# A four-layer residual kernel with a re-ordered prologue, an earlier LoRA split and a last batch whose neighbours TensorE sums

**Trace summary.** How to read it: one execution, slowest core, us unless ns; L and a number is a source line. 1 busy time by engine, 2 the same in 40 slices (tenths; PEclk the granted TensorE clock), 3 DMA queues, 4 the chain that set the end, 5 groups by cost and what they waited for, 6 DMA issues and landing times.

```text
span 309.1 us, 4914 instructions
## 1 busy us (share of the span) xinstructions
PE 275.8 (89%) x1322; PEld 210.8 (68%) x1330; DVE 232.0 (75%) x362; ACT 173.2 (56%) x293; POOL 195.9 (63%) x157
## 2 busy tenths in 40 slices
PE   5876967889898999899989998999999999999960
PEld 1333555578676887788768876887788876888840
DVE  4672669796959975897679777977797869874366
ACT  1226354945585577746775568556945594465220
POOL 2221036586259955997399839993899469935632
PEclk9767799999999999999999999999999999999995
DMA  7799252030023016300830064006400530012023
GB/s 232 293 250 397 65 119 68 1 74 13 0 75 97 1 61 164 102 2 1 219 106 0 0 188 135 0 0 170 137 16 0 158 98 0 0 71 68 0 102 104
DMA packets 15923, 27.71 MB, mean 90 GB/s; under 512 B 4786, under 2 KB 9266, under 8 KB 15650
## 3 DMA queue, kind: packets, MB, share of 16 engines
q1 hardware_dynamic: 15186, 27.26, 29.6%
q10 hardware_dynamic: 720, 0.24, 0.3%
HBM read 19.10 MB, written 4.19 MB: 75 GB/s over the span
## 4 chain that ended last, share of the span: by engine, by line
PE 62%; DVE 18%; ACT 9%; issue 7%; DMA 2%; DVEq 1%; SPq 0%; ACTq 0%
PE rb L331 7%; PE rb L333 7%; PE rb L332 7%; PE ob L331 6%; PE ob L332 6%; PE ob L333 6%; PE xb L331 4%; PE xb L333 3%; PE xb L332 3%; DVE lb L966 3%; DVE w_sum L987 3%; ACT xb L630 3%; PE tb L473 3%; PE ob L342 2%; PE tb L447 2%
## 5 line engine op out<-in xcount | busy, mean ns | idle before, releaser
L699 ACT ACTIVATE hid_hi<-rb 128x512 fp32r<-128x512 f32 x64 | 38.1, 597 | 62.3 <-PE rb L333 62.2
L1167 POOL TENSOR_TENSOR wi_lo<-w_sum,wi_hi 128x512 fp32r<-128x512 f32 x32 | 40.8, 1295 | 45.5 <-ACT wi_hi L706 45.5
L993 DVE SCALAR_TENSOR_TENSOR hid_lo<-rb,hid_hi 128x512 fp32r<-128x512 f32 x64 | 43.8, 685 | 26.4 <-ACT hid_hi L699 26.3
L1167 POOL TENSOR_TENSOR wo_lo<-w_sum,wo_hi 128x512 fp32r<-128x512 f32 x32 | 48.2, 1527 | 24.1 <-ACT wo_hi L706 24.1
L331 PE MATMUL ob<-hid_hi,wo_hi 128*128 128x512 f32 x128 | 52.3, 408 | 1.7 <-DVE hid_lo L993 1.0
L331 PE MATMUL rb<-x_hi,wi_hi 128*128 128x512 f32 x128 | 50.3, 393 | 2.2 <-POOL wi_lo L1167 1.3
L332 PE MATMUL ob<-hid_lo,wo_hi 128*128 128x512 f32 x128 | 50.2, 392 | 0.0
L333 PE MATMUL ob<-hid_hi,wo_lo 128*128 128x512 f32 x128 | 50.0, 391 | 0.0
L332 PE MATMUL rb<-x_lo,wi_hi 128*128 128x512 f32 x128 | 50.0, 390 | 0.0
L333 PE MATMUL rb<-x_hi,wi_lo 128*128 128x512 f32 x128 | 49.9, 390 | 0.0
L331 PEld LDWEIGHTS ob<-hid_hi,wo_hi 128*128 128x128 f32 x128 | 24.1, 188 | 8.6 <-issue 2.7
(11 more groups left out here) (154 smaller groups left out, 553.5 us busy)
## 6 DMA issues: line engine op xcount, KB each, us to landing
scratch<-xT_dram SPq DMA_DIRECT2D x8, 512.0 KB, 6.3
xn<-xn_dram SPq DMA_DIRECT2D x8, 512.0 KB, 4.1
x_next<-x SPq DMA_DIRECT2D x16, 224.0 KB, 2.6
out_dram<-scratch SPq DMA_DIRECT2D x7, 512.0 KB, 2.6
la_raw<-la_expert_dram SPq DMA_DIRECT2D x8, 320.0 KB, 4.0
lb_raw<-lb_expert_dram SPq DMA_DIRECT2D x8, 320.0 KB, 5.0
wc_raw<-wc_dram SPq DMA_DIRECT2D x8, 256.0 KB, 2.6
wi<-wi_dram SPq DMA_DIRECT2D x1, 1024.0 KB, 8.7
```

The costliest lines, as they stand in the source:

```text
L699: act.activation(hid_hi[:, k % 2, :], rb[k % 2][:, :], ACT.Relu).then_inc(s["hid_hi_done"], 1)
L993: v.scalar_tensor_tensor(out=hid_lo[:, k % 2, :], in0=rb[k % 2][:, :], scalar=0.0, in1=hid_hi[:, k % 2, :].bitcast(F32), op0=ALU.max, op1= ...
L1167: pool.tensor_tensor(wfold(FOLDS[i], "lo"), w_sum[:, i % WS, :], wfold(FOLDS[i], "hi").bitcast(F32), ALU.subtract).then_inc(s["w_lo_done"], 1)
```

**Old kernel.**

| what | before |
|---|---|
| median of 3 runs | 310.31 us (309.34 to 311.6) |
| profiled execution, its own time | 310.95 us |
| its span in the profile | 309.1 us |
| busy TensorE, VectorE, ScalarE, GpSimd | 275.8, 232.0, 173.2, 195.9 us |
| TensorE busy and granted clock, 0 to 20 us | 13.79 us, 0.87 |
| the same, 20 to 40 us | 16.26 us, 0.70 |
| the same, 40 to 60 us | 16.12 us, 1.00 |
| the same, 60 to 80 us | 17.92 us, 1.00 |
| the same, 80 to 105 us | 22.82 us, 1.00 |
| the same, 137 to 169 us (about one step) | 31.06 us, 1.00 |
| the same, 296 to 309.1 us | 2.61 us, 0.71 |

**Computes.**

```python
# layer 0: pooled attention; the mask kind (prefix, postfix, all but self) is a batch's type
scores = tanh(hidden @ W1 + b1) @ v
p = softmax(where(mask, scores[:, None, :], -1e30))
x = x + (p @ hidden) / cnt
# layer 1: one of 31 matrices for each batch
x = x + x @ W[cat] + b[cat]
# layer 2: MLP with a common and an expert LoRA on both matrices (alpha 2, ranks 16 and 16)
h = relu(x @ wi.T + 2 * (x @ A.T) @ B.T + expert_lora(x))
x = x + h @ wo.T + 2 * (h @ A2.T) @ B2.T + expert_lora(h)
# layer 3: neighbours along features (zX) and along tokens (zY), reflected at the ends
x = x + zX * lap_features(x) + zY * lap_tokens(x) + zR * x * (1 - x)
```

**Modification.** Loads: `b1v` and the common LoRA parts are issued by ScalarE's queue; `ids`, the first mask and the first expert LoRA move ahead of the third projection input, and `wi` and `wo` ahead of the fifth. The prologue is re-ordered on all engines. The logits of batches 0 and 1 take their row maxima as float32 (`sel_f`, `rowmax[0]`), so that the first group's three-part bfloat16 copy (`m3[0]`) is gone; the block maxima and the rows are spread into other banks, and the second group's scores are copied to SBUF by ScalarE before they are scanned. In each step the first part of the LoRA rounding and split (`round_lora(n, 0)`, `split_lora(n, 0)`) moves to the step's head. For the last batch, TensorE sums neighbours with two scaled matrices over features and a scaled identity with shifted tokens, in place of six copies by DMA; GpSimd still sums the token neighbours of the first half.

```diff
# SyncE
             load_xT(0)
             sp.dma_start(w1[:, :, :], w1_d).then_inc(s["ld_w1"], 16)
+            sp.dma_start(ids[:, :], ids_d).then_inc(s["ld_ids"], 16)
             load_xT(1)
-            sp.dma_start(b1v[:, :], b1v_d).then_inc(s["ld_w1"], 16)
-            sp.dma_start(ids[:, :], ids_d).then_inc(s["ld_ids"], 16)
             load_xn(0, 0)
+            sp.wait_ge(s["ld_ids"], 16)
+            load_mask(0)
+            load_lora(0)
             load_xT(2)
             load_xT(3)
...
+            load_wc(0, 0)
+            sp.dma_start(wi[:, :, :], wi_d).then_inc(s["ld_wi"], 16)
+            sp.dma_start(wo[:, :, :], wo_d).then_inc(s["ld_wo"], 16)
             load_xT(4)
             load_xT(5)
...
             for c in range(C):
-                sp.wait_ge(s["end_x3"], c + 1)
-                for to, at in shifts(1 - c):
-                    sp.dma_start(x3_next[to, 1 - c, :], x3[at, c, :]).then_inc(end_shifted[1 - c], 16)
-            for i, c in enumerate((1, 0)):
-                sp.wait_ge(s["out_done"], B + i)
+                sp.wait_ge(s["out_done"], B + c)
                 sp.dma_start(out_d[B - 1, :, c, :], t_out[:, c, :]).then_inc(s["end_stored"], 16)
# TensorE
+            def spread_blocks():
+                pe.wait_ge(s["srow_step"], 3)
+                blocks = rowmax[0][:, S:S + J]
+                for b in GROUPS[0]:
+                    pe.matmul(tb_[:, 0, b * J:(b + 1) * J], sel_f[:, b, :], blocks, start=True, stop=True)
+                pe.matmul(tb_[:, 0, B * J:(B + 1) * J], sel_f[:, 2, :], blocks, start=True, stop=True).then_inc(s["spread_mm"], 1)
+            def spread_rows():
+                pe.matmul(tb_[:, 1, :], sel_f[:, 2, :], rowmax[0][:, 0:S], start=True, stop=True).then_inc(s["spread_mm"], 1)
...
                 if isinstance(n, int) and n < 2:
+                    if n == 0:
+                        pe.wait_ge(s["rowmax_done"], 1)
+                        pe.wait_ge(s["sel_f_done"], 4)
+                        pe.wait_ge(s["diag_first"], 16)
...
+                    pe.matmul(xb[1][:, :], sel_f[:, n, :], rowmax[0][:, 0:S], start=True, stop=False)
...
+            def neighbours_last():
+                pe.wait_ge(s["nbr_done"], 1)
+                for c in (1, 0):
+                    pe.wait_ge(s["end_x3"], 2 - c)
+                    mm = pe.matmul(tb_[:, c, :], nbr_end[:, c, :], x3[:, 1 - c, :], start=True, stop=c == 0)
+                mm.then_inc(s["end_near"], 1)
+                for to, at in ((slice(1, S), slice(0, S - 1)), (slice(0, S - 1), slice(1, S)), (slice(0, 1), slice(1, 2)),
+                               (slice(S - 1, S), slice(S - 2, S - 1))):
+                    mm = pe.matmul(tb_[:, 1, to], nbr_end[:, C, :], x3[:, 1, at], start=False, stop=to.start == S - 1)
+                mm.then_inc(s["end_near"], 1)
...
-            keep_warm(12)
-            pe.wait_ge(s["ld_w1"], 32)
+            keep_warm(18)
+            pe.wait_ge(s["ld_w1"], 16)
             project(0)
+            keep_warm(3)
             score_rows(0)
             score(0)
+            keep_warm(12)
+            logits(0)
+            spread_blocks()
+            spread_rows()
+            carry_sums(0, 0)
             project(1)
-            spread_maxima(0)
-            project(2)
-            carry_sums(0, 0)
-            logits(0)
-            score(1)
             pool_block(0, 0)
             pool_block(0, 1)
-            project(3)
+            score(1)
+            fold(0, FOLDS[0])
             pool_block(0, 2)
             pool_block(0, 3)
-            score(2)
+            fold(0, FOLDS[1])
             for j in range(J):
                 turn(0, j)
-            score(3)
-            score_rows(1)
-            fold(0, FOLDS[0])
-            fold(0, FOLDS[1])
+            project(2)
             layer1(0)
             fold(0, FOLDS[2])
             fold(0, FOLDS[3])
+            score(2)
+            project(3)
# TensorE, step 0 only: score(3) behind hidden 1; hidden 2, folds 6 and 7, score_rows(1), hidden 3, output 0, output 1
# ScalarE, prologue
             tanh(0)
             split_h(0)
-            tanh(1)
             act.wait_ge(s["ld_cf"], 16)
-            place_mid(0)
+            act.wait_ge(s["ld_common"], 2 * 16)
+            round_lora(0, 0)
+            exps(0)
             spread_e(0)
             spread_coef(0)
             round_carry(0)
-            exps(0)
             round_coef(0)
+            tanh(1)
...
# ScalarE, each step
                 relu_hidden(b, 0)
+                if not first and not last:
+                    round_lora(n, 0)
                 relu_hidden(b, 1)
...
                 relu_hidden(b, 2)
-                round_lora(n, 0)
+                if not first:
+                    linear(b - 1)
...
# VectorE, prologue
-            scan_rows(0)
+            scan_before(0)
+            scan_behind(0)
             join_maxima(0)
             scores_in(0)
-            part_high(0)
-            part_mid(0)
+            block_maxima(0)
+            split_lora(0, 0)
             spread_in(0)
-            part_low(0)
...
# VectorE, each step
                 split_hidden(b, 0)
+                if not first and not last:
+                    split_lora(n, 0)
+                split_hidden(b, 1)
...
-                split_lora(n, 0)
                 split_hidden(b, 3)
-                split_lora(n, 1)
                 add_w(n, 0)
                 add_w(n, 1)
+                split_lora(n, 1)
# VectorE, end
                     link(v.tensor_tensor(t_lin[:, c, :], t_lin[:, c, :], x3[:, c, :], ALU.mult))
-                    link(v.scalar_tensor_tensor(out=t_quad[:, c, :], in0=x3[:, 1 - c, :], scalar=z_x, in1=t_lin[:, c, :],
-                                                op0=ALU.mult, op1=ALU.add))
+                v.wait_ge(s["end_y"], 3)
+                link(v.scalar_tensor_tensor(out=t_quad[:, 0, :], in0=t_y[:, 0, :], scalar=z_y, in1=t_lin[:, 0, :],
+                                            op0=ALU.mult, op1=ALU.add))
                 v.wait_ge(s["stored"], 16 * b)
-                for c in (1, 0):
-                    v.wait_ge(s["end_y"], 3 * (c + 1))
-                    link(v.scalar_tensor_tensor(out=t_quad[:, c, :], in0=t_y[:, c, :], scalar=z_y, in1=t_quad[:, c, :],
-                                                op0=ALU.mult, op1=ALU.add))
-                    v.wait_ge(end_shifted[c], SHIFTS // C * 16)
-                    v.scalar_tensor_tensor(out=t_out[:, c, :], in0=x3_next[:, c, :], scalar=z_x, in1=t_quad[:, c, :],
-                                           op0=ALU.mult, op1=ALU.add).then_inc(s["out_done"], 1)
+                for c, sums in enumerate((t_quad, t_lin)):
+                    v.wait_ge(s["end_near"], c + 1)
+                    v.tensor_tensor(t_out[:, c, :], tb_[:, c, :], sums[:, c, :], ALU.add).then_inc(s["out_done"], 1)
```

More of the change, by code:

```diff
@@ L104, in build @@
         diagmask = sb("diagmask", [P, B, P], BF16)
-        m3 = [sb(f"m3{g}", [P, S + J], BF16) for g in range(2)]
+        m3 = sb("m3", [P, S + J], BF16)
         scol = [sb(f"scol{g}", [P, J, 3 * Q]) for g in range(2)]
@@ L151, in build @@
         x3_next = sb("x3_next", [P, C, S])
+        nbr = sb("nbr", [P, C, P])
+        nbr_end = sb("nbr_end", [P, C + 1, P])
         xT = scratch[:, :].rearrange("p (r c s) -> p r c s", r=XR, c=C)
@@ L157, in build @@
         rowbuf = [x2[:, :, :, :].rearrange("p a c s -> p (a c s)"), scratch[:, 0:4 * S]]
-        rowmax = sb("rowmax", [P, S + J])
+        srow1 = scratch[:, 4 * S:5 * S]
+        rowmax = [sb(f"rowmax{g}", [P, S + J]) for g in range(2)]
         rest = sb("rest", [3 * Q, S + J])
@@ L176, in build @@
         x3_done quad_done out_done dve_step den_step prod_done
-        zeros_done warm_zero end_out end_x3 end_lin end_y end_stored xn_ones ones_done lora_hi_done lora_done
-        wc_res_done wc_lo_done w_lo_done srow_step mid_done mid_placed rowmax_done sel_f_done
+        zeros_done warm_zero ld_nbr nbr_done end_out end_x3 end_lin end_y end_near end_stored xn_ones ones_done lora_hi_done lora_done
+        wc_res_done wc_lo_done w_lo_done srow_copied srow_step mid_done mid_placed rowmax_done sel_f_done
         row_types y_done near_done shifted diag_first diag_rest stored""".split()
         s = {n: sem(n) for n in names}
-        end_shifted = [sem(f"end_shifted{c}") for c in range(C)]
         ld_xT = [sem(f"ld_xT{i}") for i in range(XR)]
@@ L209, in wfold, with fold_bank @@
             return {"raw": wo, "hi": wo_hi, "lo": wo_lo}[part][:, 2 * f[1]:2 * f[1] + 2, :].rearrange("p k d -> p (k d)")
+        def fold_bank(n, i):
+            return rb[i % 2] if isinstance(n, int) and n == 0 and i < 2 else tb_[:, i % 2, :]
         def near_features(eng, b):
@@ L394, in carry_sums @@
                     pe.wait_ge(s["xn_ones"], 1)
-                if isinstance(n, int) and n in (0, 2):
-                    pe.wait_ge(s["coef_raw_done"], group(n) + 1)
+                if isinstance(n, int) and n == 2:
```

(172 more changed lines are left out.)

123 lines of the change are left out of this document (55 added, 68 removed).

**Estimate beforehand.** TensorE was taken to bound the repeated steps, a TensorE, VectorE and ScalarE chain the prologue, and VectorE the tail. Gains of 5 us (prologue), 4 us (steps) and 3 us (tail), 12 us off 310.3, gave 298 us, range 291 to 305 us.

**After the run.** Run time went up by 3.9%.

The changed kernel takes 322.84 us (median of 4 runs, 322.24 to 323.93); the kernel before, 310.96 us. The ratio is 1.039, 95% interval 1.034 to 1.045: the change costs about 12 us.

What follows compares the result with a forecast made beforehand.

Steps and rivals of the forecast that it cites:

- The steps: Seven repeated steps: the fold's wait for the second LoRA operand, 0.8 us each, should go; 4 us gain counted.
- The prologue: Before the steps: two projections, 7.2 us, leave batch 0's chain, about 2 us given back in step 0; net 5 us gain.
- The tail: After the last residual sum: three VectorE pieces of about 0.75 us and one of 1.42 us go; 3 us gain counted.
- The other side: Step 0 delayed 10 us, each step's second hidden block stalled 0.8 us: 314 us; slower by over 1% given 0.04.

**Why the prediction was wrong.**

**The steps.** The forecast was 4 us of gain in the steps, on the ground that the fold's wait for the second LoRA operand, 0.8 us a step, would go, and that "VectorE's work is the same and the hidden block that it delays has slack". The wait went. The step that failed is the second half: it asked whether the work fits at the head of the step, and not whether its data are there. They were not. The expert's LoRA load is issued by SyncE behind the store of the previous result, and lands about 5 us later; ScalarE, told to round it ahead of hidden block 1, stood idle for 3.8 us a step (18.8 us in five) with that block finished, and TensorE, out of work, for 1.8 to 2.6 us. Five steps went from 159.37 to 174.54 us: this is the main cause, and it is more than the whole loss of 12 us. Two runs show it. The early split alone, put into the kernel before, took 326.62 us against 311.62 us. With the early split kept and the load alone issued ahead of the store, the changed kernel took 303.51 us, at 31.1 us a step. The 0.8 us a step that were forecast are there in that run, 31.9 to 31.1 us, and no wait for hidden block 1 shows in it: with the data there, the slack was enough. The trace of the kernel before already held the answer: `lb_raw` was issued at 148.53 us, 5.0 us to landing, while the head of that step, behind the rounding of block 0, was at 150.73 us.

The early load was possible all along. In one step of the changed kernel the old operands were last read at 170.7 us, and the load that overwrites them was issued only at 186 to 187 us, because SyncE takes its list in order and the store's wait stood ahead of it. The Trainium skill, on the page "DMA: Bandwidth & Descriptors", section "Rules for kernel authors", advises to issue a DMA early, compute, and wait on its semaphore late. The changed kernel moved the wait earlier and left the issue where it was, and its measured cost, 15.2 us in five steps, agrees with that rule. The same page of the Trainium skill, in "Anatomy of one DMA", a section written for DMAs that GpSimd issues, says that DMA engines do not wait on semaphores and that any such wait is held on the issuing sequencer before the DMA is dispatched. The DMAs here are SyncE's, and their order agrees: the load followed the store by 1.9 us in each step shown, and went out 13 us before the store once it stood ahead.

**What the stall was made of.** Of the 3.0 us that a step grew on average, 1.8 us are idle time of TensorE (14.03 us in the five steps, 4.76 before) and 1.2 us are busy time (160.51 us, 154.61 before). The idle time is the 2.4 us wait for the low part of hidden block 1, less the 0.5 us by which the fold's wait fell (3.9 us in the five steps before, 1.2 us after). The busy time goes with a lower clock: in four of the five steps the granted clock was 0.95 and TensorE was busy for 1.3 to 1.5 us longer than in the kernel before. In one of them TensorE, 2.56 us idle, then ran at 0.50 of its clock from 160.80 to 163.70 us, which is the 1.2 GHz level. The Trainium skill, page "TensorE: Matmul & The Clock Gate", Part 1, says that the clock is throttled by default and that activity releases it. This row agrees. In the third step, behind a wait of 2.40 us, the clock stayed at 1.00; TensorE was busy for 0.25 us longer than before and idle for 2.9 us longer, 1.20 us of it a wait of the fold, and the chain there runs through the exponentials and the second split. So the step was as long with the clock down as with it up.

**The prologue.** The forecast was 5 us net: 7.2 us off the chain, by two projections of later batches that were to run under other work, and 2 us given back in step 0. Layer 2 of batch 0 did begin earlier by 5.4 us, at 40.88 instead of 46.25 us. The chain of waits lists four projections, 8.5 us in all, where it listed three, 10.8 us; but the overlap that was forecast is in the timeline. The last operand of batch 0's pooling was ready at 25.16 us, and the projection in front of the pooling ended at 26.05; the transposed block was split at 34.73 us, and the projection behind the transposes had ended at 33.78. So one held up batch 0 by about 0.9 us and the other not at all. A part that the forecast did not name is the clock: with 0.91 granted in place of 0.70 from 20 to 40 us the later projections took 1.9 to 2.8 us each, not 3.6. How the 5.4 us divides between the overlap and the clock no run shows.

The prologue also holds the mistake of the steps. The first LoRA rounding stands ahead of the exponentials on ScalarE, which was idle for 2.10 us until its load had landed, at 18.8 us; TensorE was idle for 3.11 us, to 22.59 us, before the matmuls of `carry_sums`, whose operand `e` ScalarE wrote from 22.18 us on, behind that rounding and behind VectorE's split of it. That these 3.11 us come from there is read from the order of the engines; no run moved that rounding.

By the transposes of batch 1 only 0.6 us was left: step 0 gave back 4.8 us, and this is the term that was mis-sized, at 2 us. From the start of layer 2 of batch 0 to those transposes TensorE was busy for 26.10 us instead of 22.57, with the last score and the score rows moved there and a stretch at 0.51 of its clock (64.89 to 68.00 us, behind 2.98 us of idle time), and idle for 5.3 us instead of 4.1. Its two longest waits there are 2.98 us for the second LoRA part's split, which in step 0 stands behind the second group's scans on VectorE, and 2.1 us for ScalarE's copy of the scores. With the load issued early it is the same: those transposes come at 72.06 us.

**The tail.** Forecast 3 us, measured 2.8: from ScalarE's last rounding to the end, 13.44 us before and 10.68 us after. TensorE's matmuls do end last, as allowed for.

**The other side.** The forecast's way to a loss named a head split that stalls each step's second hidden block by 0.8 us, with step 0 delayed by 10 us, for 314 us in all. The place was right, the cause and the size were not: the stall is a wait for data, 3.8 us a step on ScalarE and 2.4 us on TensorE, and batch 1's transposes at the end of step 0 came 0.6 us earlier, not 10 us later.

Without the late load the forecast of 298 us would still have been 5.5 us too low: with the load issued early the kernel took 303.51 us. That is 8.1 us less than the 311.62 us of the kernel before beside it, where 12 us were forecast, and the prologue's missing 4 us are about that difference.

**What to carry to other kernels.**

When work moves to an earlier place, look up when each of its inputs is ready, a DMA's landing above all, and compare that time with the new place; that the engine has room there is only half the question. A load's issue has to move with its first use: in a queue that is taken in order, a load behind a store waits for whatever the store waits for, however long its own buffer has been free. And a move that goes with several others is not undone by moving it back alone: the order around it has moved too.

**What the runs showed that was not expected.**

A wait of one engine on one load set the length of the whole step, though no engine was busy for more than 94% of it: the loop from the last sum of one result through its store, the load behind it and the rounding, to the next output matmul, closes on itself once in each step, so the loss, 2.4 to 3.3 us, came back in all five steps in which a store stands ahead of the load, and not in the step to the transposes of batch 2 (34.08 us against 34.25), where none does.

The same VectorE instruction, the last sum of a result over 128x1024, took 1.82 us in a step of the kernel before and 2.69 us in a step of the changed one. The traces show what goes with it: GpSimd's subtraction over 128x1024 (`h_lo`) ran beside it for 0.73 us in the first case and for 1.61 us in the second, and where GpSimd was idle beside it, near the end of each kernel, it took 1.27 to 1.28 us. In all 25 such sums of the five kernels that GpSimd's subtraction overlaps, the sum took 1.07 to 1.09 us and the length of the overlap on top of it. In the changed kernel it stands on the loop; in the kernel with the early load it took 2.69 us too, and the step took 31.1 us all the same.
